# Two expert scores per sequence spread by products with the unit matrix, and the second half's blocks and picks at earlier steps

## The diff under test

In Q, the score rows of experts 0 and 1 of each sequence no longer go through DRAM: TensorE multiplies a column of scores, repeated 128 times as the stationary operand, by the unit matrix, which leaves the scores on all partitions of a PSUM bank (4 products of 128x128 for each expert, put before expert 0's step), and DVE multiplies from that bank. The other six experts use the DRAM way as before, in three pairs per sequence. In E, all blocks of the second half come one step sooner, and the picks of sequence 2 two steps sooner, which is ahead of the root of N's sum of sequence 0.

```diff
+SPREAD = 2
+SCORE_PAIRS = (EXPERTS - SPREAD) // 2
-ROUTE0_AT, RANK_AT, BLOCKS_AT, PICK_AT, COMB0_AT = [15, 24, 33, 42], [28, 46], [38, 54], [53, 54, 70, 70], [55, 57, 71, 73]
+ROUTE0_AT, RANK_AT, BLOCKS_AT, PICK_AT, COMB0_AT = [15, 24, 33, 42], [28, 46], [38, 53], [53, 54, 68, 70], [55, 57, 71, 73]
...
+            def spread_scores(g, ex):
+                psum, sig = take_bank(e, ("spread", g, ex))
+                for t in range(TILES):
+                    ins = e.matmul(psum[:, t * P:(t + 1) * P], route[g][:, t, 1, ex:ex + 1].to_broadcast([P, P]),
+                                   ident, start=True, stop=True)
+                ins.then_inc(sig, 1)
...
                 elif kind == "expert1":
                     _, g, ex = piece
+                    for near in (0, 1) if ex == 0 else (ex + 1,):
+                        if near < SPREAD:
+                            spread_scores(g, near)
                     if ex > 0:
                         n = g * EXPERTS + ex - 1
-                        e.wait_ge(scaled_done, n + 1)
+                        if ex - 1 < SPREAD:
+                            wait_read(e, "spread", g, ex - 1)
+                        else:
+                            e.wait_ge(scaled_done, g * (EXPERTS - SPREAD) + ex - SPREAD)
...
-                        e.wait_ge(scores_in[n // 2 % 3], 16 * (n // 6 + 1))
-                        e.tensor_tensor(scaled[n % 3], hT_of("p", g), score_pairs[n // 2 % 3][:, n % 2, :].unsqueeze(1)
-                                        .to_broadcast([P, KD, SEQ]), ALU.mult).then_inc(scaled_done, 1)
+                        if ex < SPREAD:
+                            psum, free = wait_written(e, "spread", g, ex)
+                            e.tensor_tensor(scaled[n % 3], hT_of("p", g), psum[:, :].unsqueeze(1)
+                                            .to_broadcast([P, KD, SEQ]), ALU.mult).then_inc(free, 1)
+                        else:
+                            q = g * SCORE_PAIRS + (ex - SPREAD) // 2
+                            e.wait_ge(scores_in[q % 3], 16 * (q // 3 + 1))
+                            e.tensor_tensor(scaled[n % 3], hT_of("p", g), score_pairs[q % 3][:, ex % 2, :].unsqueeze(1)
+                                            .to_broadcast([P, KD, SEQ]), ALU.mult).then_inc(scaled_done, 1)
...
-                    for pair in range(2) if kind == "rows1" else (2 + piece[2] // 2,):
-                        q = g * EXPERTS // 2 + pair
+                    for pair in range(2) if kind == "rows1" else (2,):
+                        q = g * SCORE_PAIRS + pair
+                        first = SPREAD + 2 * pair
...
-                        e.dma_start(score_pairs[q % 3], score_dram[g, 2 * pair:2 * pair + 2, :].partition_broadcast(P)
+                        e.dma_start(score_pairs[q % 3], score_dram[g, first:first + 2, :].partition_broadcast(P)
```

More of the change, by code:

```diff
@@ L808, in scalar @@
                         if g >= 2:
-                            e.wait_ge(scaled_done, EXPERTS * (g - 1))
+                            e.wait_ge(scaled_done, (EXPERTS - SPREAD) * (g - 1))
                     elif LATER_TURN[piece] < 2:
@@ L1565, in sync @@
                                     ).then_inc(sorted_out[2 * a + (i - 3) % 2], 16)
-                elif kind == "rows1" or kind == "expert1" and piece[2] in (0, 2):
+                elif kind == "rows1" or kind == "expert1" and piece[2] == 0:
                     g = piece[1]
```

## The computation

```python
# E: rows sorted by expert, fc, relu^2, proj, picked back and summed
out = jnp.einsum('nec,ne->nc', y, w_tok)
# N: conv, silu, dt, decay, scan, gate, out projection
return jnp.einsum('blc,dc->bld', combined, out_proj_w)
# Q
routed = xt[token_idx]
routed = (routed.astype(jnp.float32) * scores_sorted[:, None]).astype(x.dtype)
xb = routed.astype(jnp.bfloat16)
for e in range(NUM_EXPERTS):
    h = jax.nn.silu(xb @ w1e.T) * (xb @ w3e.T)
    oe = (h @ w2e.T).astype(routed.dtype)
    out_r = out_r + jnp.where((expert_ids == e)[:, None], oe, 0.0)
```

## The kernel as it stood

| | us |
|---|---|
| median of 3 runs (lowest, highest) | 1127.83 (1127.24, 1129.49) |
| the profiled execution's own time | 1129.22 |
| its span in the profile | 1127.4 |
| PE busy | 954.8 (85%) |
| DVE busy | 717.2 (64%) |
| ACT busy | 489.8 (43%) |
| POOL busy | 335.4 (30%) |

### Its profile

One profiled execution on the slowest core, in us unless ns is written; L12 is line 12 of the kernel. 1 busy time (PEld: TensorE's weight loads), 2 busy tenths in 40 slices (PEclk: granted clock), 3 DMA queues, 4 the chain that ended last, 5 costly groups with the idle time before them and its releaser, 6 DMA issues.

```text
span 1127.4 us, 20749 instructions
## 1 busy us (share of the span) xinstructions
PE 954.8 (85%) x8005; PEld 594.7 (53%) x8012; DVE 717.2 (64%) x1456; ACT 489.8 (43%) x884; POOL 335.4 (30%) x385
## 2 busy tenths in 40 slices
PE   4898999899989999969999999967984657946674
PEld 3455555555555556546666658856653423524242
DVE  2598789768986898931324434325568666787636
ACT  2554644365436544521232223423775236773222
POOL 2718054524463345510001231362002511001101
PEclk9999999899999999989999999978998668977877
DMA  8201034502311224121000025553110120020221
GB/s 310 82 30 49 6 94 134 172 6 57 83 26 29 54 59 125 53 96 69 0 1 1 24 79 155 167 173 104 38 38 23 57 75 1 21 73 1 94 74 39
DMA packets 57919, 78.15 MB, mean 69 GB/s; under 512 B 17344, under 2 KB 41408, under 8 KB 57184
## 3 DMA queue, kind: packets, MB, share of 16 engines
q1 hardware_dynamic: 54128, 66.84, 18.9%
q0 software_dynamic: 3504, 9.97, 3.2%
q10 hardware_dynamic: 192, 0.03, 0.0%
HBM read 57.60 MB, written 18.68 MB: 68 GB/s over the span
## 4 chain that ended last, share of the span: by engine, by line
PE 53%; DVE 18%; POOL 8%; issue 8%; ACT 6%; DMA 4%; SPq 3%; DVEq 0%; POOLq 0%; ACTq 0%
PE bank L460 32%; PE bank L684 4%; PE dots_mem L627 4%; DVE area L1052 3%; POOL sorted_rows L1467 2%; PE dots_mem L542 2%; PE bank L548 2%; PE bank L476 2%; PE bank L560 2%; PE dots_mem L460 2%; POOL w_in L1481 2%; DVE stats L1061 2%; DVE rowB L1052 2%; DVE quad_mem L1362 1%; DVE area L1330 1%
## 5 line engine op out<-in xcount | busy, mean ns | idle before, releaser
L460 PE MATMUL bank<-hT,w_in 128*128 128x512 f32 x576 | 266.2, 607 | 13.1 <-DVE rowB L1052 9.0
L1052 DVE SCALAR_TENSOR_TENSOR area<-bank,params,area 128x511 f32<-128x511 f32 (+2 forms) x213 | 157.9, 742 | 41.2 <-ACT area L779 40.1
L460 PEld LDWEIGHTS bank<-hT,w_in 128*128 128x128 f32 x576 | 105.8, 193 | 127.5 <-issue 108.6
L1052 DVE SCALAR_TENSOR_TENSOR rowB<-bank,params,rowB 128x511 f32<-128x511 f32 (+2 forms) x192 | 142.2, 741 | 39.9 <-ACT rowB L779 39.6
L1404 POOL TENSOR_SCALAR stats<-stats 128x4 f32<-128x4 f32 (+1 forms) x37 | 9.2, 247 | 465.1 <-DVE stats L1065 426.2
L1420 POOL TENSOR_TENSOR area<-area,consts 128x512 f32<-128x512 f32 x64 | 82.9, 1296 | 183.4 <-DMA area<-cum_rows 183.3
L684 PE MATMUL bank<-w_in,quad_mem 128*128 x368 | 94.2, 398 | 4.1 <-issue 3.7
L779 ACT ACTIVATE rowB<-bank,params 128x512 f32<-128x512 f32 x64 | 49.7, 777 | 104.8 <-PE bank L460 104.8
L460 PE MATMUL bank<-quad_mem,XN 128*128 128x512 bf16 x121 | 41.4, 478 | 53.4 <-DVE quad_mem L1362 52.9
L779 ACT ACTIVATE area<-bank,params 128x512 f32<-128x512 f32 x71 | 55.1, 776 | 66.6 <-PE bank L460 66.3
L1200 DVE TENSOR_TENSOR area<-bank,area 128x512 f32<-128x512 f32 x32 | 22.1, 691 | 93.9 <-PE bank L460 88.8
(11 more groups left out here) (217 smaller groups left out, 1721.1 us busy)
## 6 DMA issues: line engine op xcount, KB each, us to landing
area<-cum_rows SPq DMA_DIRECT2D x128, 128.0 KB, 3.1
sorted_rows<-quad_mem SPq DMA_DIRECT2D x2, 2944.0 KB, 15.7
quad_mem<-sorted_rows SPq DMA_DIRECT2D x22, 256.0 KB, 3.4
expert_rows<-quad_mem SPq DMA_DIRECT2D x22, 256.0 KB, 2.2
w_in<-in_w_in SPq DMA_DIRECT2D x9, 512.0 KB, 7.3
y_mem<-score_rows SPq DMA_DIRECT2D x6, 512.0 KB, 4.1
wide<-score_rows SPq DMA_DIRECT2D x5, 512.0 KB, 5.1
w_in<-score_rows SPq DMA_DIRECT2D x5, 512.0 KB, 4.8
```

The lines of the kernel that those rows point to most:

```text
L460: ins = e.matmul(psum[:, cols], lhsT, rhs, start=(i == 0), stop=(i == len(pairs) - 1))
L1052: ins = e.scalar_tensor_tensor(out=dst[:, s:SEQ], in0=banks[b][:, 0:SEQ - s], scalar=w(TAPS - 1 - s), in1=dst[:, s:SEQ], op0=ALU.mult, op1 ...
```

## On the chip

The edit saved 1.0% of the run time.

| | us |
|---|---|
| before, median of 4 runs | 1128.20 (1127.24 to 1129.49) |
| after, median of 4 runs | 1117.03 (1114.13 to 1119.23) |
| ratio, 95% interval | 0.9899 (0.9868 to 0.9929) |
| profiled execution after, its span | 1119.23, 1117.4 |

Faster by 1.0%, some 11 us (by the interval 8 to 15). In the kernel after, line 1481 (picks) is line 1504, 1404 and 1409 (roots) 1427 and 1432, 476 (turn) 486, 460 (products) 463, 738 (turned scores) 748; line 469 holds the spreading. The score products, line 1362, are line 1380 where they read the spread scores and 1385 otherwise.

What follows compares the result with a forecast made beforehand. No engine full where the change acts; a chain through in-order queues bounds it, POOL limiting in the picks' stretch. -7.2 - 1.5 - 0.9 - 0.6 + 1.5 = -8.7 us, so 1119.0 us expected, range 1111 to 1126.

Steps and rivals of the forecast that it cites:

- Q's turn of sequence 0 would start when TensorE comes free: TensorE before Q's turn of sequence 0: with 8 picks ahead of N's root, turn starts at 885.3, 7.2 us won.
- Some of the turn and routing may run faster without the idle time: Turn and routing behind TensorE's idle time in sequence 0: some may run faster without it, counted as 1.5 us.
- The score way is worth less than its DMA: Waits for the scores' DMA: 0.9 us won on DVE in sequence 0, 0.3 each on TensorE in sequences 2 and 3.
- The eight products cost at most about 2 us: Spreading products on TensorE: at most about 2 us by eight turns (1.97); in sequence 1 they cost up to 1.5.
- The rival: Another block's relu precedes first half's sums on DVE; N's start slips some 4 us, ending near 1132; slower had 0.07.

## Afterwards

### Why the prediction was right, and which terms were mis-sized

The main cause: in the kernel before, 16 indirect DMAs (22 us of GpSimd's queue, 866.56 to 888.53) stood ahead of one small root that Q of sequence 0 needed, whose input was ready at 877.63. Moving the root between the two groups of 8 picks, and nothing else, made the kernel 7 us faster (ratio 0.9933, 0.9902 to 0.9963), though the picked rows then came later. The new steps without the spread scores gave 9 us (0.9918, 0.9886 to 0.9950), the spread scores without the new steps nothing that can be measured (0.9994, 0.9975 to 1.0014). The whole change gave 0.9899 (0.9868 to 0.9929).

In what follows, N's sum is the product that ends N for a sequence, Q's turn is TensorE's transposition of the rows that Q starts from, the turned scores are the 8 score rows that leave TensorE after the routing, and a score product is VectorE's multiplication of the hidden state by one expert's scores.

Point by point, with what the prediction said first:

- *Q's turn of sequence 0 would start when TensorE comes free, 7.2 us won.* So it was: from the start of N's sum of sequence 1 to Q's turn it took 16.55 us before and 9.14 after, 7.4 won.
- *Some of the turn and routing may run faster without the idle time, 1.5 us.* This is the term that was mis-sized. The stretch from the turn to the end of the turned scores took 13.0 us before (892.51 to 905.53) and 9.75 after (889.62 to 899.37): 3.3 us. TensorE ran it at a granted clock of 0.53 before and 1.00 after. With TensorE kept busy by idle products through the wait, and the wait left as it was, the same stretch took 7.8 us. The 9.75 hold a new wait of 1.81 us for VectorE's routing, ahead of the turned scores, so about 5 us were freed and 3.3 arrived. The Trainium skill, in "TensorE: Matmul & The Clock Gate", section "What's actually happening", has the rule: "the default state is throttled, and activity releases the throttle." The trace agrees, by the two clocks above.
- *The score way is worth less than its DMA: 0.9 us in sequence 0, 0.3 each in sequences 2 and 3.* Right in kind, too small in size. In sequence 0, from the end of the turned scores to the first product, 6.34 us became 4.87, 1.5 won; with the picks out of the way and the scores still by DRAM, VectorE waited 1.48 us for them. In sequences 2 and 3, from the turned scores to the first expert product, 8.45 and 8.14 us both became 7.67, so 0.8 and 0.5 won. Most of the DMA's time had been filled by TensorE's sum of the sequence before, which still stands ahead of expert 0 and now waits for the spreading as well.
- *The eight products cost at most about 2 us; in sequence 1 up to 1.5 are lost.* They take 1.95 us, but that the size came out is luck: it was taken from eight turns at the lower clock (1.97; they take 1.04 at full clock), and the products, which run at full clock, take as long because each stands as two records. The loss in sequence 1 is a term that did not come true: in its stretch TensorE waited 1.86 us for ScalarE, and the products now fill that wait, as the second pair of row groups below shows. From the turned scores of sequence 1 to those of sequence 2 it is 69.5 us before, 69.3 after, and 69.5 with the spread scores alone.
- *The rival: a further block's relu ahead of the first half's sums on VectorE makes N's start slip by some 4 us.* The slip is there and was given back. The first pair of row groups below is of VectorE's blocks and GpSimd's first pick of the second group, before and then after: GpSimd's wait for the sums grows from 4.56 to 7.69 us, since a second relu runs ahead of them. But the block done then is not left to do later: from the second half's first turn to N's sum of sequence 1 it is 129.95 us before and 130.03 after (128.3 to 131.2 over the eight traces), and with the blocks alone a step sooner the kernel took 1128.44 us (1.0007, 0.9988 to 1.0026).

The timeline before:

```profile
752.41 0.69 DVE L1302 TENSOR_SCALAR quad_mem<-bank 128x512 f32<-128x512 f32 x1 [20.11 <-PE bank L684]
...
756.51 0.94 POOL L1481 DMA_INDIRECT wide<-expert_rows,totals  x1 [4.56 <-DVE quad_mem L1308]
```

And after:

```profile
756.85 0.69 DVE L1319 TENSOR_SCALAR quad_mem<-bank 128x512 f32<-128x512 f32 x1 [20.18 <-PE bank L694]
759.92 0.69 DVE L1319 TENSOR_SCALAR quad_mem<-bank 128x512 f32<-128x512 f32 x1 [2.37 <-PE bank L694]
...
764.01 0.94 POOL L1504 DMA_INDIRECT wide<-expert_rows,totals  x1 [7.69 <-DVE quad_mem L1325]
```

In sequence 1's stretch, before:

```profile
988.55 7.15 PE L460 MATMUL dots_mem<-y_mem,area 128*128 128x256 f32 x32 [1.86 <-ACT quad_mem L953]
```

And after, with the spreading in that place:

```profile
977.71 1.95 PE L469 MATMUL bank<-consts,route 128*128 128x128 f32 x16
...
979.73 7.14 PE L463 MATMUL dots_mem<-y_mem,area 128*128 128x256 f32 x32
```

The terms as the traces show them: 7.4 + 3.3 + 1.5 from N's sum of sequence 1 to the first score product, 1.3 in sequences 2 and 3, and nothing lost in sequence 1, are 13.5 us, where the prediction had 8.7. The two profiled spans differ by 10.0, because the one after came 4.5 us later to N's sum of sequence 1, by the scatter ahead of the change, and gained 1.0 more that no row here assigns; it lies between the first score product and the turned scores of sequence 1, which are 65.6 us apart before and 64.5 after. The medians differ by 11.2.

Open: whether the blocks' earlier step is worth anything beside the picks'. With the picks alone moved VectorE waited 2.90 us for the root held back, but the time, 1121.26 us (0.9920, 0.9882 to 0.9958), can't be told from that of both moves, 1119.51.

Open too: what the spread scores are worth in the end. The traces give them 1.5 us in sequence 0 and 1.3 in sequences 2 and 3, the time of the kernel with them alone nothing. One thing that could hide a gain of that size is TensorE's clock in the routing of sequence 3. The same 8 products there, before and then with the blocks alone a step sooner:

```profile
1080.59 5.95 PE L460 MATMUL bank<-w_in,XN 128*128 128x512 f32 x8
```

```profile
1079.45 3.68 PE L460 MATMUL bank<-w_in,XN 128*128 128x512 f32 x8
```

From the turn of sequence 3 to its turned scores it is 13.4 us in the one and 9.9 in the other, at granted clocks of 0.58 and 0.79, though the two kernels are the same there. It is the long form, 13.7 and 13.8 us, in both traces with the spread scores, and in two of the six without. Whether the spreading brings it about more often can't be told from so few.

### What to carry to other kernels

On an engine that issues gathers and also does small arithmetic for others, place the gathers by what stands behind them in its queue: ask at which moment each small result could be ready, and move the gathers into the idle time ahead or behind the result. When a wait ahead of TensorE goes, count the stretch behind it at the full clock too, from a row of the same shape at either level. Before a DMA round trip is replaced, look at what the waiting engines do meanwhile: 6 us of transfer were worth 0.5 to 1.5 in the traces here, and in the time nothing that could be measured.

### What the runs showed of the hardware

- An indirect DMA of 128 rows of 1 KB held GpSimd's queue 0.94 to 1.56 us, with 0.30 between two: 22 us for 16. The Trainium skill, in "Perfetto Trace Analysis", section "DMA Instruction — SWDGE (GPSIMD)", says that the end the profiler gives for such a DMA is the end of writing its descriptors, not of moving the data. The trace agrees: before, the last pick ended at 888.53, and VectorE waited for picked rows until 890.28.
- An f32 product stands in the trace as two matmul records (30 for 15 products, 16 for 8), a turn of f32 values as one (8 for 8). A 128x512 product took 0.87 us at the full clock; who plans by the mean of a record plans half the time.
- The same work ahead of the change ended up to 4.4 us apart (the first turn of the second half's blocks began between 746.01 and 750.45 in the eight traces), and the routing of sequence 3, the same work in all, took about 10 us in four traces and 13.4 to 14.1 in the other four, with a granted clock of 0.78 or 0.79 and of 0.55 to 0.58, so a few microseconds between two single traces need a landmark on either side before they are put down to an edit.
